# Block lists made in single steps, and the head of the second token phase among the last expert blocks

## What was changed

`plan` is cut into single steps (`plan_steps`), and `program` gives each of them a place of its own in DVE's sequence: the early list's steps a seventh of a group apart behind `rank_base` of group 23, its moved steps an eighth of a group apart; the rest list's steps two to a block from the seventh block on, the moved ones from the 33rd. A step waits for the one ahead of it, with other work in between. There are 25 + 5 steps for the early list of gnn0, 23 + 5 for its rest list, 23 + 4 and 24 + 4 in gnn1, 13 more DVE rows in all.

The rest list of gnn0 has 16 segments in place of 8: for each expert the blocks with rows of the first 24 groups come first, all others behind (`mid_i` and what follows). So the blocks below 103 hold all rows of groups 0 to 23, and x of gnn1's first groups is complete when they are scattered. The number of blocks stays 135.

SP issues three adj loads and four x loads of gnn1 at block `NEXT_FROM` = 118, after waiting for the scatters of blocks 97 to 102; `AHEAD` lists the stages of gnn1's first groups that now stand among exp0's blocks 114 to 134, by engine, and the block. Blocks from 122 on use the small set of PSUM banks, since gnn1's stages have banks 0 and 1. gnn1 takes x_res as its first x buffers, and the blocks' other buffers change place accordingly (`hb`, `zb`, `zbT`, `row_in`). Ahead of exp0's first block ACT and DVE wait for the stages linear1 and linear2 of gnn0 in place of scores and v. ACT's table for Exp is loaded ahead of the first softmax and not ahead of gnn1; constants for the lists are made at the start (eight iotas in place of seven memsets).

```diff
@@ -126,7 +126,18 @@
 Z_BUFS = {"ln0": 1, "ln1": 1, "ln2": 1, "ln3": 2, "gate": 1}
 ROW_BUFS, OUT_BUFS = 10, 6
 SEEN = {"gnn0": 24, "gnn1": 24}
-MOVE_AT, FILL_FROM = 24, 26
+MOVE_AT, FILL_FROM, NEXT_FROM = 32, 34, 118
+MOVED = ("row_at", "b_code", "pack2", "pack4", "words")
+AHEAD = {
+    "POOL": (("mask", 0, 114), ("mask", 1, 115), ("mask_self", 0, 116), ("ln0_pow", 0, 118), ("ln0_pow", 1, 121),
+             ("mask_self", 1, 123)),
+    "DVE": (("ln0_stats", 0, 115), ("ln0_aggr", 0, 115), ("ln0_prep", 0, 115), ("ln0_shift", 0, 119), ("ln0_stats", 1, 120),
+            ("ln0_aggr", 1, 120), ("ln0_prep", 1, 120), ("ln0_shift", 1, 124), ("ln0_stats", 2, 127), ("ln0_aggr", 2, 127),
+            ("ln0_prep", 2, 127)),
+    "ACT": (("ln0_apply", 0, 122), ("xn_copy", 0, 126), ("q_copy", 0, 129), ("k_copy", 0, 130), ("ln0_apply", 1, 130),
+            ("xn_copy", 1, 133), ("v_copy", 0, 134)),
+    "PE": (("xn_turn", 0, 124), ("q", 0, 127), ("k", 0, 128), ("xn_turn", 1, 132), ("v", 0, 133)),
+}
 ENTERS = {
     "gnn0": ("ln3_weigh", "gate_stats", "gate_apply", "gate_turn", "hid0", "hid3", "logits", "logit_turn", "number", "onehot"),
     "gnn1": ("rden_turn", "mix", "linear", "gate_stats", "gate_pow", "gate_apply", "gate_copy", "logits", "logit_turn",
+def plan_steps(gate, which):
+
+    n = CLASSES[gate]
+    first, pairs = which == "early", gate == "gnn1"
+    width = n if first or pairs else 2 * n
+    sums = ("sum_in",) + tuple(f"sum{k}" for k in range((width - 1).bit_length()))
+    if first:
+        head = ("cnt_i", "cnt_s", "nblk") if pairs else ("cnt_i", "mid_i", "cnt_s", "nblk", "mid_s", "mid_lo", "mid_hi")
+    else:
+        head = ("cnt_i", "fill_at", "cleared", "cnt_s", "full", "nblk")
+    place = ("from", "offset", "pick", "starts") + (() if first else ("beyond",)) + ("start_at", "codes", "code_at")
+    used = ("used_to", "used_from", "used") if first else ()
+    return head + sums + ("begins", "past", "begun", "at") + place + used + tuple(
+        step for step in MOVED if step != "pack4" or PER_WORD["exp" + gate[-1]] == 8)
+
+
...
+    ahead = AHEAD.get(engine, ())
+    taken = {(stage, g) for stage, g, _ in ahead} if phase == "gnn1" else set()
+    free = [(block_slot(b), 1 if engine == "PE" else 2, b, ("block", b, b)) for b in range(-4, n)]
+    if phase == "gnn0":
+        free += [(block_slot(b) - 0.5, 0, k, ("ahead", stage, g)) for k, (stage, g, b) in enumerate(ahead)]
...
-        items.append((slot("rank_base", SEEN[phase] - 1) + 0.5, 3, 0, ("early", 0, 0)))
-        items.append((slot("rank_base", groups - 5) + 0.5, 3, 1, ("early", 1, 1)))
-        items += [(end + len(enters) + 0.5 + 12 * k, 3, k, ("rest", k, k)) for k in range(2)]
-    fixed = [item for _, _, _, item in items if item[0] == "stage"]
+        for which in ("early", "rest"):
+            steps = plan_steps(phase, which)
+            for k, step in enumerate(steps):
+                moved = step in MOVED
+                k -= steps.index("row_at") if moved else 0
+                if which == "rest":
+                    at = end + len(enters) + (26.5 if moved else 0.5) + k / 2
+                elif moved:
+                    at = slot("rank_base", groups - 5) + 0.5 + k * STEP[phase] / 8
+                else:
+                    at = slot("rank_base", SEEN[phase] - 1) + 0.25 + (k * STEP[phase] / 7 if k > 1 else k / 4)
+                free.append((at, 3, k, (which, step, step)))
@@ -198,7 +237,8 @@
     for s in range(-3, n):
         for kind, b in (("turn", s + 3), ("out", s), ("up", s + 2)):
             if 0 <= b < n:
-                banks = (FEW if b < MANY_FROM else MANY)[phase][kind]
+                few = b < MANY_FROM or phase == "exp0" and b >= NEXT_FROM + 4
+                banks = (FEW if few else MANY)[phase][kind]
-        x_of = {"gnn0": x_in, "gnn1": x_in + x_res[1:1 + X_BUFS]}
+        x_of = {"gnn0": x_in, "gnn1": x_res[1:1 + X_BUFS] + x_in}
         ranks = bufs("ranks", 2, [P, TILES, PAIRS])
 
-        row_in = [flat(t[:, :, :])[:, k * ROW:(k + 1) * ROW] for t in x_in for k in range(3)][:ROW_BUFS]
-        hb = [t.rearrange("p (c f) -> p c f", c=C) for t in (flat(scored[0][:, :, :]), flat(scored[1][:, :, :]), qT[0][:, :])]
-        zb = [qT[1][:, k * P:(k + 1) * P] for k in range(3)]
-        zbT = [xnT[0][:, k * P:(k + 1) * P] for k in range(3)]
+        row_in = {e: [flat(t[:, :, :])[:, k * ROW:(k + 1) * ROW] for t in of for k in range(3)][:ROW_BUFS]
+                  for e, of in (("exp0", x_in), ("exp1", x_res[1:]))}
+        hb = {e: [t.rearrange("p (c f) -> p c f", c=C) for t in (flat(scored[0][:, :, :]), flat(scored[1][:, :, :]), of[:, :])]
+              for e, of in (("exp0", zT[1][0]), ("exp1", qT[0]))}
+        zb = {e: [of[:, k * P:(k + 1) * P] for k in range(3)] for e, of in (("exp0", zT[0][0]), ("exp1", qT[1]))}
+        zbT = {e: [of[:, k * P:(k + 1) * P] for k in range(3)] for e, of in (("exp0", zT[0][1]), ("exp1", xnT[0]))}
...
+            def first_loads_of_gnn1():
+                p = phases["gnn1"]
+                seen = 4 * SEEN["gnn0"] + CLASSES["gnn0"] - 1
+                for b in range(seen - OUT_BUFS, seen):
+                    wait_out(sp, "exp0", b)
+                for g in range(ADJ_BUFS):
+                    load_adj(p, g)
+                for g in range(X_BUFS):
+                    load_x(p, g)
 
...
-                for g in range(ADJ_BUFS):
-                    load_adj(p, g)
                 for b in range(blocks["exp0"] - OUT_BUFS, blocks["exp0"]):
                     wait_out(sp, "exp0", b)
                 for g in range(groups):
-                    load_x(p, g)
+                    if g >= X_BUFS:
+                        load_x(p, g)
                     if g >= ADJ_BUFS:
                         load_adj(p, g)
...
                     if b == MOVE_AT:
                         move_plan(gate, "rest")
+                    if (phase, b) == ("exp0", NEXT_FROM):
+                        first_loads_of_gnn1()
...
+                        phases[GATE_OF[phase]].wait(act, "scores" if two else "linear2", groups - 1)
...
             for name, phase in zip(GNN, EXP):
-                if name == "gnn1":
-                    act.preload_act_table(ACT.Exp)
...
-                def make(name, ins):
-                    planned[0] += 1
-                    assert planned[0] == plan_at(gate, which, name)
-                    ins.then_inc(plan_dve, 1)
-                    dve.wait_ge(plan_dve, planned[0])
+                if planned[0]:
+                    dve.wait_ge(plan_dve, planned[0])
+                planned[0] += 1
+                assert planned[0] == plan_at(gate, which, step)
...
+                    done = dve.tensor_tensor(cnt_i[:, 0:n], base[:, 0:n], (base_start if first else start_less)[:, 0:n], ALU.subtract)
+                elif step == "mid_i":
+                    done = dve.tensor_tensor(mid_i[:, :], base[:, 0:n], start_less[:, 0:n], ALU.subtract)
+                elif step == "cnt_s":
+                    done = dve.tensor_scalar(cnt_s[:, 0:n], cnt_i[:, 0:n], 7, None, ALU.arith_shift_right)
+                elif step == "mid_s":
+                    done = dve.tensor_scalar(mid_s[:, :], mid_i[:, :], 7, None, ALU.arith_shift_right)
+                elif step == "mid_lo":
+                    done = dve.tensor_copy(seg_lo[:, n:2 * n], mid_s[:, :])
+                elif step == "mid_hi":
+                    done = dve.tensor_copy(seg_hi[:, 0:n], mid_s[:, :])
...
                         dve.wait_ge(loaded_late, 16 * (len(late_loads) + (1 if two else 0)))
-                        for stage in ("scores", "v"):
+                        for stage in ("scores", "v") if two else ("linear1", "linear2"):
```

More of the change, by code:

```diff
@@ L1032, in _ @@
                         block_step(g)
+                    elif kind == "ahead":
+                        step(phases["gnn1"], stage, g)
                     else:
@@ L1180, in _ @@
                     else:
[L1181 removed]
+                        step(phases["gnn1" if kind == "ahead" else name], stage, g)
         @block.vector
```

214 lines of the change are left out of this document (116 added, 98 removed).

## The program it belongs to

```python
def reference(x, adj, ...):
    x = x + _L0_gnn_ref(_layernorm(x), adj, ...)   # one-head attention masked by adj, two swish+layernorm+linear steps
    x = x + _L0_ffn_ref(_layernorm(x), ...)        # gelu(x W1), router takes 1 of 8 experts: p_e * (H Wd[e] + bd[e])
    x = x + _L1_gnn_ref(_layernorm(x), adj, ...)   # four-head masked attention, linear, relu
    x = x + _L1_ffn_ref(_layernorm(x), ...)        # router takes 2 of 8 experts, each gelu(x W1[e]+b1[e]) W2[e]+b2[e]
    return x
```

## The kernel as it stood

| | us |
|---|---|
| median of 3 runs (1545.94 to 1551.78) | 1546.34 |
| profiled execution | 1557.39 |
| its span | 1555.6 |
| PE busy | 1406.2 (90%) |
| DVE busy | 1269.0 (82%) |
| ACT busy | 1258.6 (81%) |
| POOL busy | 957.4 (62%) |

### One profiled run, no edit

How to read it: one execution, slowest core, us unless ns; L and a number is a source line. 1 busy time by engine, 2 the same in 40 slices (tenths; PEclk the granted TensorE clock), 3 DMA queues, 4 the chain that set the end, 5 groups by cost and what they waited for, 6 DMA issues and landing times. The chain is left out here.

```text
span 1555.6 us, 49255 instructions
## 1 busy us (share of the span) xinstructions
PE 1406.2 (90%) x12758; PEld 1156.2 (74%) x12790; DVE 1269.0 (82%) x5942; ACT 1258.6 (81%) x4010; POOL 957.4 (62%) x1024
## 2 busy tenths in 40 slices
PE   5899999999998799999959999999988779999997
PEld 4667676776665799999936666666656669999997
DVE  5999999999985566555438999999998768888886
ACT  2899999999996456555559999999988658998986
POOL 2468888788775555454444777777765445555544
PEclk8999999999998899999979999999999889999999
DMA  5643665253101232222221222222201114322221
GB/s 163 170 123 86 210 161 135 82 136 97 55 23 47 55 85 74 70 70 64 75 82 46 63 66 77 64 66 64 66 26 42 36 53 104 88 67 68 62 63 29
DMA packets 161354, 124.96 MB, mean 80 GB/s; under 512 B 19033, under 2 KB 145802, under 8 KB 160062
## 3 DMA queue, kind: packets, MB, share of 16 engines
q1 hardware_dynamic: 141844, 78.90, 18.7%
q0 software_dynamic: 18624, 42.65, 9.6%
q10 hardware_dynamic: 618, 0.27, 0.1%
HBM read 76.55 MB, written 55.81 MB: 85 GB/s over the span
## 5 line engine op out<-in xcount | busy, mean ns | idle before, releaser
L1160 ACT ACTIVATE scored<-bank,cols 128x128 f32<-128x128 f32 x776 | 221.3, 368 | 119.3 <-PE bank L994 83.8
L754 POOL DMA_INDIRECT sorted_gnn<-y_out,slot x256 | 259.8, 1015 | 78.8 <-issue 66.1
L759 POOL DMA_INDIRECT out<-yb,x_in x155 | 156.2, 1008 | 160.2 <-issue 100.3
L1007 PE MATMUL bank<-w_down,scored 128*128 x1552 | 213.6, 281 | 10.1 <-ACT scored L1160 5.3
L731 POOL TENSOR_TENSOR rstd_ln<-ve_ln,half_neg 128x4 f32<-128x4 f32 x160 | 172.1, 1083 | 73.2 <-DVE ve_ln L1254 72.0
L759 POOL DMA_INDIRECT x<-yb,x_in x135 | 132.0, 978 | 137.6 <-issue 70.5
L1007 PEld LDWEIGHTS bank<-w_down,scored 128*128 128x128 f32 x1552 | 193.6, 195 | 16.2 <-issue 14.8
L1080 ACT ACTIVATE prob<-bank,far 128x128 f32<-128x128 f32 x512 | 188.6, 438 | 5.7 <-DVE far L1380 5.7
L1529 DVE SCALAR_TENSOR_TENSOR x_in<-down_b,x_in 128x128 f32<-128x128 f32 x445 | 155.9, 350 | 6.2 <-issue 2.5
L1160 ACT ACTIVATE qT<-bank,cols 128x128 f32<-128x128 f32 x384 | 109.7, 369 | 52.9 <-PE bank L994 47.9
L994 PE MATMUL bank<-xnT,f_w 128*128 128x128 f32 x1080 | 145.4, 278 | 0.2 <-ACT scored L1160 0.2
(11 more groups left out here) (248 smaller groups left out, 3834.7 us busy)
## 6 DMA issues: line engine op xcount, KB each, us to landing
x_in<-sorted_gnn SPq DMA_DIRECT2D x290, 66.5 KB
adj_in<-in_adj SPq DMA_DIRECT2D x64, 256.0 KB
x_in<-in_x SPq DMA_DIRECT2D x32, 256.0 KB
x_plus<-lnf_b SPq DMA_DIRECT2D x8, 1024.0 KB
x_plus<-in_x POOLq DMA_DIRECT2D x8, 1024.0 KB
x_res<-x_plus SPq DMA_DIRECT2D x32, 256.0 KB, 4.1
sorted_gnn<-y_out,slot POOLq DMA_INDIRECT x256
x_in<-x SPq DMA_DIRECT2D x16, 256.0 KB
```

Of the source, the lines that this page charges most:

```text
L754: pool.indirect_dma_start(sorted_rows[name], bass.IndirectOffsetOnAxis(slot[g % 2][:, t:t + 1], 0), y[:, t, :], None).then_inc(scattered[g ...
L759: pool.indirect_dma_start({"exp0": x2, "exp1": out_rows}[phase], bass.IndirectOffsetOnAxis(row_in[b % ROW_BUFS][:, TOKEN:TOKEN + 1].bitcas ...
L1007: last = pe.matmul(to, hb[b % 3][:, k * each + c, :], row_of(w_down[phase], e * each + c), start=c == 0, stop=c == each - 1)
L1160: last = act.activation(hb[b % 3][:, c, :], bank[place["up", b][0]][:, c * P:(c + 1) * P], ACT.Gelu, bias=cols[:, bass.ds(at, 1)] if two e ...
```

## On the chip

Faster: a run takes 1.1% less time than it did.

The changed kernel takes 1532.6 us (median of four runs, 1529.9 to 1535.3), the kernel before 1547.9 beside it (four runs, 1545.9 to 1551.8). The ratio is 0.9888 with a 95% interval of 0.9859 to 0.9916: 17.3 us faster, between 13.0 and 21.8; the two medians by themselves are 15.3 us apart, inside this interval. In a later session (e5) the ratio was 0.9877 (0.9855 to 0.9900). The forecast of 28.8 us had the right mechanism in part and was too large; the measured median lies 1.6 us above the upper end of the range, its ratio applied to the median that the forecast stood on (1529) just inside.

The account below looks back on a forecast made before the run. The prediction took the long stages to be at an engine's limit, with time to win only at the seams. Its terms summed to 28.8 us, taking the median from 1546.3 to 1517.5 us, range 1505 to 1531.

Parts of the forecast that it names:

- Term 1: Early list of gnn0: spreading the 3.7 us DVE burst gives back 1.2 us, between -1.4 and 3.7.
- Term 2: Early list of gnn1: spreading the burst on DVE, which sets the pace, gains 1.9 us, between -0.5 and 4.2.
- Term 3: Rest list of gnn0, in exp0's first blocks: spreading the burst gains 4.5 us, between 3.0 and 6.1.
- term 4: Rest list of gnn1, in exp1's first blocks: spreading the burst gains 8 us, between 5.0 and 10.8.
- the forecast's own sign: The prediction is wrong if, among other signs, the idle after the lists' old place stays.
- the rival: Row loads and POOL's unpaused scatters, not bursts, hold each token phase's first blocks: sum 16.3, time 1530 us; chance 0.08.
- Term 5: Head of gnn1 among exp0's last blocks: 20.2 us saved less 7.0 delay gains 13.2, between 4.0 and 15.7.
- The head: Turn from exp0 to gnn1: 17.3 us before the first scores go, plus 3.0 for group 1's work done ahead.
- The delay: Exp0's last blocks end 7.0 us later: 4.5 for PE's added work, 2.0 for small banks, 0.5 for ACT.
- Coupled banks: Small PSUM banks let ACT's head work hold back PE in exp0's last blocks: delay 18.8, time 1529 us; chance 0.13.
- A step costs the same wherever it stands: Small dependent list steps on DVE cost 0.206 us apart as in a burst: time 1522.5 us; chance 0.08.
- The slower case: gnn1's x arrives too late for DVE's statistics at block 115, needing 42 us to eat the gain; chance 0.03.

Follow-up runs that it names:

- e5: The changed kernel as it is, run again for a second profile and time: 0.9877 of the kernel before.
- e4: The kernel before, bursts kept, with the last token scatters of groups 30 and 31 one behind every third block: 1.0065 of the kernel before.
- e1: The changed kernel with each block list made in one burst again, overlap with gnn1 kept: 0.9957 of the kernel before.
- e3: The changed kernel with the last token scatters of groups 30 and 31 one behind every third block: 0.9884 of the kernel before.
- e2: The changed kernel without overlap: no gnn1 stages among exp0's blocks, large bank set, loads behind the last row load: 0.9958 of the kernel before.
- e7: The changed kernel without gnn1 stages among exp0's blocks, loads behind the last row load, small banks from block 122 kept: 0.9962 of the kernel before.
- e8: The changed kernel with gnn1's seven loads one by one, adj at blocks 108 to 114, x at 118 to 124: 0.9866 of the kernel before.

## Review

### Why the prediction was right or wrong, by its steps

- **The base of the sum.** The forecast was made against one profiled execution and carried over to the median unchanged. That was sound, but the two profiles differ by 27.4 us where the kernels differ by 17.3. Of the rest, 2.5 us lie before group 0's count in gnn0 and 4.2 after block 20 of exp1. Neither is the change: e4, without it, has the shortest start of all, and e5, the same kernel, has in the last stretch what the kernel before has (277.5 and 276.9).
- **Term 1, forecast 1.2, between -1.4 and 3.7.** Under-sized: 4.7 (stretch A, which can be read to 2 or 3). The group alone was 2.2 (e4), 3.4 (before) and 4.9 (e1) longer with the burst than without, so most of a burst of 3.7 us is not made up for; and the 25 steps, set apart, cost not 2.5 us but nothing that shows: the group takes its usual 15.7, and so do the next three what they took before, within 0.5. "An engine near its limit" was wrong for this place: DVE was busy 13.15 of 15.68 us, ACT 15.65.
- **Term 2, forecast 1.9.** 1.3 (stretch B), near. Here DVE does set the pace, and the 23 steps cost 3.1 us, 0.13 each, in place of 2.3.
- **Term 3, forecast 4.5, at least 3.0, and term 4, forecast 8, at least 5.0.** Wrong, and here most of the missing gain lies. Turn 0 to turn 17 of exp0 takes 55.1 and 55.5 us with bursts, 54.0 to 57.4 with spread steps, so term 3 is nothing that can be seen; term 4 is 1.0. The idle after the lists' old place stayed, by the forecast's own sign a failure. The step that failed is the lower bound: the idle "that ends on the DVE instruction behind the burst" was taken as the burst's. The row named the last thing to come, and the burst filled a hole that POOL's run of scatters makes anyway; what it is worth by itself (4.2 us in exp0, 2.6 in exp1) shows only with the run apart (e3, e4). The forecast had seen the sign of it, 1.02 us of standing still inside the burst, and gave the rival 0.08, although POOL's eight DMAs without a pause stood in the same trace (1245.01 to 1254.83). The rival's price, 1530, is what came, in part by chance: it has term 1 too small by 3.5 and term 4 by 1.0, and terms 2 and 5 too large by 2.1.
- **Term 5, forecast 13.2, between 4.0 and 15.7.** 11.7 by stretches, 10.9 by times: near. The head: 17.3 us fell away as forecast, but the 3.0 for group 1's part did not show (24.9 us between the first and the third scores in the changed kernel, 23.3 to 24.9 in its like, 22.8 to 25.5 in the kernels without the overlap). The delay was forecast as 4.5 + 2.0 + 0.5 = 7.0; the blocks 110 to 134 take 54.0 in the changed kernel against 48.3 in e2, which has a stall of 2.8 at block 127 that is not of this change: 5.7 to 8.5. Within it the banks cost less than 1 and not 2.0 (e7), and the loads, costed at nothing, cost 1.5 (e8): DVE did wait 3.3 us for a row load behind the seven.
- **The rivals.** Coupled banks: fell, since the delay is 5.7 to 8.5 and not 18.8, and the banks alone cost less than 1 (e7). A step costs the same wherever it stands: fell. With 13 more instructions in the kernel, stretches A and B are 6 us shorter, and the same steps in one burst (e1) cost 4.9 us in the group where spread they cost nothing. The Trainium skill, "VectorE: DVE Perf Modes", section "The DRAIN you can't avoid", says that chaining operations without semaphores saves nothing: eight copies one behind the other took 13.88 us either way. That is about operations in a chain; no run here repeats it, and it does not price steps with other work between them, which cost from nothing to 0.13 us here against 0.206 in the chain. The slower case: DVE waited 3.3 us, for a row load and not for x, and 42 were needed.
- **The range.** That the time came out about at its upper end (1531) and not far beyond is owed to the rivals for which it had been widened, not to the sum, which was 11.5 us too large. Its lower end, where "terms 2 to 5 stand near their upper ends (28.8 + 12)", adds up wrongly: these four give 9.2 more, and 11.7 only with term 1.

The sum of what was measured, 4.7 + 1.3 + 1.0 + 11.7 = 18.7, agrees with 17.3 (13.0 to 21.8) and 19.1 (e5).

### What to carry to other kernels

An idle time that ends on a burst is not the burst's until another engine's queue has been looked at: here the hole stayed when the burst went, and followed the scatters when these were moved. Two causes can cover one hole, and then taking away either alone shows nothing (exp0: 54.0 to 57.4 with one or both, 50.8 with neither). Small dependent steps are free among other work where another engine sets the pace, and not where theirs does. Work that is pulled ahead onto full engines costs its own length and pays as long as the gap that it closes is longer, but every engine of the head must come along, since loads alone left POOL next in line. Two profiles of two kernels can differ by more than the kernels do: compare stretches that the change touches with those that it does not.
